# Two-layer pre-activation block: half of a row copy to the DMA queue, loads and inverse transforms reordered, TensorE's loop written out

## What was changed

SyncE now copies the lowest 32 partitions of layer 0's `mid` by DMA (`shift`), where VectorE copied the lower 64; TensorE waits for both. The DMA copies stand in SyncE's program between loads and stores, and the loads of the next images' first chunks move. Two of the four inverse transforms of an image come before layer 1, the other two in it, and ScalarE takes them at other chunks. The second small matmul of the statistics comes straight behind the first. TensorE's program for the 16 images is written out; the other engines keep their loop over pairs of images.

```diff
-INV = (2, 5, 8, 11)
+INV = (-1, -1, 4, 9)
+INV_HI = (1, 2, 7, 12)
...
+        mid_in = [sem(f"mid_in{i}") for i in range(RING)]
...
+        def shifts(k):
+            g0 = GC * (k % RING)
+            i = 1 if k == 0 else 0
+            return [(mid[0][0:32, :, g0 + i:g0 + GC, :], win[0][0:32, :, g0 + i:g0 + GC, :])]
+
         def skews(a, k):
             slot = k % RING
             g0 = GC * slot
-            i = 1 if a == k == 0 else 0
-            r = [(mid[a][0:64, :, g0 + i:g0 + GC, :], win[a][0:64, :, g0 + i:g0 + GC, :])]
+            r = [(mid[1][0:64, :, g0:g0 + GC, :], win[1][0:64, :, g0:g0 + GC, :])] if a else []
...
                 if m < 2:
                     wait(sp, xe_in[m], 64 * b)
                     step_over()
-                    wait(sp, o_st[m], 64 * (4 * (b - 2) + 1))
...
+            def shift(b, k):
+                wait(sp, conv[0], 2 * NC * b + 2 * (k - RING + 1))
+                step_over()
+                sp.wait_ge(lo_out, made(0, b, k)[0] + 1)
+                for dst, src in shifts(k):
+                    sp.dma_start(dst, src).then_inc(mid_in[k % RING], 16)
+
             def body(b, par, more, inverts):
-                load(b, par, NC // 2 - 1)
+                for m in (6, 7):
+                    load(b, par, m)
+                shift(b, 7)
+                if more:
+                    for m in range(2):
+                        load(b + 1, 1 - par, m)
+                shift(b, 8)
                 if inverts:
                     sp.wait_ge(inv_ps, IP * (b + 2))
                     load_modes(sp, b + 2)
-                sp.wait_ge(skewed[0], NC * b + NC)
+                for k in range(9, NC):
+                    shift(b, k)
+                sp.wait_ge(conv[0], 2 * NC * b + 2 * (NC - RING) + 1)
                 sp.dma_start(mid[0][0:32, :, 0:1, :], win[0][96:128, :, GR - 1:GR, :]).then_inc(below0, 16)
+                if more:
+                    for k in range(EC):
+                        shift(b + 1, k)
                 for m in range(NC // 2):
                     store(b, par, m)
-                    if inverts and m in (1, 2):
-                        load(b + 2, par, m - 1)
-                    if more and m > 2:
+                    if more and 3 <= m < 7:
                         load(b + 1, 1 - par, m - 1)
+                    if more and m >= 5:
+                        shift(b + 1, m - 1)
...
@@ ScalarE, layer 1
-                    if inverts and k - 3 in INV:
-                        invert(b + 2, INV.index(k - 3), par)
+                    if inverts and k in INV_HI:
+                        invert(b + 2, INV_HI.index(k), par)
@@ VectorE, behind the statistics, for k in range(RING - 1)
                     skew(1, b, k)
+                    if inverts and k:
+                        invert(b + 2, k - 1, par)
@@ TensorE
                 if k < NC:
                     pe.wait_ge(skewed[a], NC * b + k + 1)
+                if a == 0 and k < NC:
+                    pe.wait_ge(mid_in[k % RING], 16 * (NC // RING * b + k // RING + 1))
...
                     layer0(b + 1, p, 1 - par)
-                    if p in (1, 2):
-                        mean(b, p - 1)
+                    if p == 1:
+                        mean(b, 0)
+                        mean(b, 1)
...
+                if inverts:
+                    invert(b + 2, 0)
+                    invert(b + 2, 1)
                 for p in range(2 * NC):
                     layer1(b, p)
...
-            turns(pe, body)
+            for b in range(B):
+                body(b, b % 2, b < B - 1, b < B - 2)
```

More of the change, by code:

```diff
@@ L844, in body @@
                     load_modes(sp, b + 2)
-                sp.wait_ge(skewed[0], NC * b + NC)
+                for k in range(9, NC):
+                    shift(b, k)
+                sp.wait_ge(conv[0], 2 * NC * b + 2 * (NC - RING) + 1)
                 sp.dma_start(mid[0][0:32, :, 0:1, :], win[0][96:128, :, GR - 1:GR, :]).then_inc(below0, 16)
+                if more:
+                    for k in range(EC):
+                        shift(b + 1, k)
                 for m in range(NC // 2):
                     store(b, par, m)
-                    if inverts and m in (1, 2):
-                        load(b + 2, par, m - 1)
-                    if more and m > 2:
+                    if more and 3 <= m < 7:
                         load(b + 1, 1 - par, m - 1)
+                    if more and m >= 5:
+                        shift(b + 1, m - 1)
             load(0, 0, 2)
             load(0, 0, 3)
+            shift(0, 0)
+            shift(0, 1)
             sp.wait_ge(inv_ps, IP)
             load_modes(sp, 1)
[L859 to L862, removed]
+            load(0, 0, 4)
+            load(0, 0, 5)
+            for k in range(2, 7):
+                shift(0, k)
             turns(sp, body)
```

## What the kernel has to compute

```python
def combi(x):                       # layer 0, on gn(x)
    feats = concat([x, x[h+1] - x[h], x[w+1] - x[w]])         # differences, zero at the edge
    diff = einsum('bchw,oc->bohw', feats, conv_w) + conv_b
    xf = rfft2(x)                   # only 32 x 32 modes of the top and of the bottom are kept
    out_ft = top modes * w1, bottom modes * w2, summed over input channels
    return diff + irfft2(out_ft)
x = x + combi(gn(x))
x = x + conv3x3(gn(x)) + bias       # layer 1
```

## The kernel as it stood

| | before |
|---|---|
| time, median of 3 | 3539.17 us |
| profiled execution | 3537.35 us, span 3535.5 us |
| PE, PEld busy | 2824.3 us (80%), 1775.0 us (50%) |
| DVE, ACT, POOL busy | 2897.7 us (82%), 2132.8 us (60%), 1652.0 us (47%) |
| DMA, mean | 128 GB/s, q1 52.8% of 16 engines |
| DVE copies to `mid` (L1000) | 1152 of 822 ns mean, 935.9 us |

### Profiler output for the unedited kernel

The page is one execution under the profiler, slowest core; times in us unless marked ns, Lnnn a source line. Parts: engine busy times, 40 slices in busy tenths (PEclk is TensorE's granted clock), DMA queues, the critical chain, the costliest instruction groups (busy, mean ns, idle before and its releaser), DMA issues.

```text
span 3535.5 us, 100423 instructions
## 1 busy us (share of the span) xinstructions
PE 2824.3 (80%) x40520; PEld 1775.0 (50%) x40520; DVE 2897.7 (82%) x5744; ACT 2132.8 (60%) x2593; POOL 1652.0 (47%) x648
## 2 busy tenths in 40 slices
PE   3767767743338999898898999889889989899897
PEld 3766666642213545545454554545455454545545
DVE  7999999945459788988889798887979888888875
ACT  5888888858726555555455555545555554555544
POOL 4777777730044444444444444434444443444533
PEclk9777677775569999999999999999999999999998
DMA  6666666636571728355372826436282644628154
GB/s 197 203 201 203 197 199 200 208 62 129 119 128 29 161 51 186 71 129 119 81 168 44 187 66 134 112 89 151 61 187 52 148 109 92 137 63 192 42 128 97
DMA packets 491724, 453.34 MB, mean 128 GB/s; under 512 B 45141, under 2 KB 488917, under 8 KB 491222
## 3 DMA queue, kind: packets, MB, share of 16 engines
q1 hardware_dynamic: 491222, 446.36, 52.8%
HBM read 294.73 MB, written 142.61 MB: 124 GB/s over the span
## 4 chain that ended last, share of the span: by engine, by line
issue 30%; POOL 23%; PE 8%; DVE 7%; ACT 1%; DMA 1%; SPq 0%; POOLq 0%; ACTq 0%; DVEq 0%
POOL im_win L873 23%; PE ps L1156 5%; DVE im_mid L1000 3%; DVE im_x L985 1%; DVE im_bs L992 1%; PE ps L1137 1%; PE ps L1129 1%; PE ps L1121 1%; DMA im_x<-in_x_dram 1%; PE ps L1172 0%; DVE im_gi L971 0%; ACT im_win L917 0%; DVE im_xe L985 0%; POOLq L872 0%; ACT im_hn L914 0%
## 5 line engine op out<-in xcount | busy, mean ns | idle before, releaser
L873 POOL TENSOR_TENSOR im_win<-im_hn,im_win 128x1024 f16<-128x1024 f32 (+1 forms) x512 | 1101.6, 2154 | 1405.5 <-ACT im_win L917 1396.9
L1156 PE MATMUL ps<-im_mid,im_lw 128*32 128x512 f16 x9792 | 1092.6, 382 | 175.1 <-DVE im_mid L1000 140.3
L1000 DVE COPY im_mid<-im_win 64x2080 f16<-64x2080 f16 (+2 forms) x1152 | 935.9, 822 | 195.9 <-POOL im_win L873 187.8
L1156 PE MATMUL ps<-im_win,im_lw 128*32 128x512 f16 x9216 | 1085.3, 396 | 0.0
L1156 PEld LDWEIGHTS ps<-im_mid,im_lw 128*32 128x32 f16 x9792 | 667.5, 99 | 585.6 <-DVE im_mid L1000 170.4
L258 POOL TENSOR_TENSOR sp_lo<-sp_xt,sp_hi 128x2048 f16<-128x2048 f32 x128 | 522.1, 4079 | 225.6 <-DVE sp_hi L411 187.6
L917 ACT CAST im_win<-im_hn 128x1024 f16<-128x1024 f32 (+1 forms) x512 | 536.9, 1049 | 16.2
L908 ACT ACTIVATE im_hn<-im_x,im_scc 128x1024 f32<-128x1024 f32 x192 | 238.7, 1243 | 500.3 <-PE ps L1137 360.1
L985 DVE SCALAR_TENSOR_TENSOR im_x<-ps,im_q,im_x 128x1024 f32<-128x1024 f32 x384 | 492.7, 1283 | 54.7 <-PE ps L1156 43.5
L1156 PEld LDWEIGHTS ps<-im_win,im_lw 128*32 128x32 f16 x9216 | 467.2, 100 | 3.3
L1137 PE MATMUL ps<-im_win,im_lw 128*64 128x512 f16 x1536 | 436.8, 393 | 9.1 <-DVE im_mid L1000 9.1
(11 more groups left out here) (128 smaller groups left out, 3663.5 us busy)
## 6 DMA issues: line engine op xcount, KB each, us to landing
sp_xt<-in_x_dram SPq DMA_DIRECT2D x128, 1024.0 KB, 5.9
im_x<-in_x_dram SPq DMA_DIRECT2D x384, 256.0 KB, 5.2
out_dram<-im_x SPq DMA_DIRECT2D x384, 256.0 KB, 4.5
im_xe<-in_x_dram SPq DMA_DIRECT2D x128, 256.0 KB, 5.3
out_dram<-im_xe SPq DMA_DIRECT2D x128, 256.0 KB, 3.9
modes<-sp_xi SPq DMA_DIRECT2D x256, 32.0 KB, 4.2
modes_scratch<-mx_g SPq DMA_DIRECT2D x16, 512.0 KB, 8.4
im_gm<-modes_scratch SPq DMA_DIRECT2D x32, 256.0 KB, 6.4
```

The lines of the kernel that those rows point to most:

```text
L873: nc.gpsimd.tensor_tensor(win[a][:, 1, g0:g0 + GC, X0:X0 + W + 1 - a], hn[h][:, :, 0:W + 1 - a], win[a][:, 0, g0:g0 + GC, X0:X0 + W + 1 - ...
L1000: last = nc.vector.tensor_copy(to, of)
L1156: last = nc.tensor.matmul(ps[32 * j:32 * j + 32, bank, W * at:W * (at + count)], lw1[:, wl, j, dx, :], rhs, start=(dx == wl == xl == at == 0),
```

## Measured

Run time went up by 6.2%.

The changed kernel takes 3757.68 us (median of four, 3753.08 to 3758.32), 218 us more than the 3539.96 us measured beside it: a ratio of 1.0617, with a 95% interval of 1.0599 to 1.0636.

What follows compares the result with a forecast made beforehand. TensorE was taken to set the pace in the image stage, with VectorE nearly as full in layer 0. Sum: 3539 - 75 - 90 - 30 + 120 = 3464, stated as 3470 us, between 3370 and 3600.

Steps and rivals of the forecast that it cites:

- the late copies: Layer 0, DMA copies queued behind bulk loads: chunk 8 arrives 8 to 12 us late per image; 8 us taken, 120 us added.
- gains: TensorE's image stage: 75 us from loop jumps, 90 us from filled waits and statistics, 30 us from layer 1's second half.
- the slower case: Late copies 12 us an image, low clock 2 to 3 us per stop, about 220 us; half the statistics gain fails; 3600 us.
- The written-out program: TensorE's loop jumps: 54 us of issue gaps plus the low clock after each, 75 us together, should go.
- The statistics: Waits for layer 1's first copies and statistics, 182 us: inverses, earlier second matmul and VectorE's lighter load save 90 us.
- a smoother layer 1: Second half of layer 1 runs smoother, saving 30 us more.
- VectorE's relief: Layer 0: VectorE loses a copy of about 0.9 us a chunk and no longer lags at the end; within the 90 us.

## Looking back

### Why the prediction was wrong

**The main cause.** The changed kernel is 218 us slower because the DMA copies of shifted rows for chunks 7 and 8 of layer 0 (two of an image's 16 chunks of rows) stand in SyncE's program behind 2 MB of loads each. TensorE stood 188 us for these two copies, about 12 us an image, and ran its matmuls for a while at a lower clock after nearly every stop (granted clock 0.50 right behind one of them, 1.00 in the like stretch before). With the same copies and the same loads, but the copies ahead, the kernel took 3505.9 us instead of 3757.7: 252 us less, with TensorE's wait for DMA copies 181 us shorter and its busy time 69 us shorter for the same matmuls. The other parts of the change, together, are worth some 32 us of gain.

The prediction, some 70 us faster than before, rested on a sum of 3464 us, 294 us too low. About 132 us of that are the late copies, charged with 120 us and worth 252; about 163 us are gains, counted as 195 us and worth some 32.

**The late copies, right in kind and mis-sized.** I had only chunk 8's copy arrive late, by 8 to 12 us, and took 8 us for an image, 120 us in all. The runs give 252 us, 16 to 17 us for an image. Three things were wrong or left out:

- I had read that the issues of the loads end when TensorE needs chunk 7 and that the DMA engines are full for some 8 us more, and then charged only chunk 8. But TensorE stood 114 us for chunk 7 and 74 us for chunk 8, together 12 us an image, the upper end of what I gave chunk 8. With only the next image's loads moved from before chunk 8, the kernel took 3662.4 us, 95 us less, and TensorE no longer stood for chunk 8. The larger part, 156 us, is gone only when chunk 7 goes ahead of this image's last loads too, and the modes (the Fourier modes of the next image but one, also loaded by SyncE) ahead of chunk 8.
- The delay has two halves. In one image chunk 8's rows were ready at 2443.35 us and the copy was issued at 2452.79: 9.4 us in SyncE's program, since eight load issues alone took 6.46 us. Then it landed 12.1 us after its issue, where the fastest copy needed 2.2 us. No run takes the two halves apart.
- The low clock after each stop stood only in the slower case of the prediction. It measured 69 us, the busy time that TensorE got back for the same matmuls when the copies went ahead.

To the second half, the late landing, the Trainium skill has a rule that fits ("DMA: Bandwidth & Descriptors", section "Queues, rings and completion order"): the DMAs that SyncE issues go through one ring on each of the 16 DMA engines, and each engine takes descriptors in ring order. This trace agrees: 8.9 to 12.1 us behind the loads, 2.2 at the least, and the wait went from 197.3 to 16.0 us by order alone.

**The written-out program, less than half as large.** I read all issue gaps of TensorE, 54 us, as the loop's jumps, and added 20 us for the clock. Alone, the written-out program gave 31 us (ratio 0.9919, 0.9898 to 0.9939). Only the gaps of 19.4 us at the first matmul of a loop turn were jumps; they went, with 12.4 us of busy time. The 34.7 us at layer 1's matmul were not the loop's: waits for VectorE's copies and "issue" there together made 175.0 us before and 177.6 with the loop written out.

**The statistics, a gain that was a loss.** I expected 6 us an image, 90 us, from inverse transforms that fill TensorE's wait, from the earlier second matmul and from a VectorE that no longer lags, and 30 us more from a smoother layer 1. The inverses and the second matmul alone, in their new places, cost 16 us (3553.5 beside 3537.4). TensorE's waits for the statistics grew from 43 to 63 us, because it now stands for the second matmul; and the wait at layer 1 shrank by only 10 us. In that run's trace ScalarE once stands 4.2 us for an inverse, with layer 1's third chunk behind it, and VectorE, which takes the inverses there too, needs 67 us more for its copies (935.9 to 1002.9). The idle time was filled on one engine and handed on by two others.

**VectorE's relief, smaller than counted.** I counted a copy of 0.9 us less per chunk on VectorE, 230 us for the 256 copies that went. From before to after the copies' time fell only from 936 to 903 us, but the moved inverses hide part of it. Beside a kernel with the same inverses, and with VectorE's full copy, it fell from 998 to 907 us: 91 us. Those left became longer: the 128 shortest took 289 ns each with the full copy and 480 ns beside the DMA copies. In the kernel's time the DMA copy in a good place brought 18 us: 3505.9 us with it, 3523.5 with VectorE's full copy and the modes ahead. These two runs also differ in where the loads stand, so the 18 us are not the copy's alone.

**The slower case** that the prediction named is the one that happened, in its first part: late copies at 12 us an image and a low clock after each stop, 220 us in all; the runs gave 12 us an image and 252 us in all. It set 3600 us because some 150 us of gains still stood against it, and these measured some 32 us.

### What to carry to other kernels

A small, urgent DMA on the queue of bulk traffic was here as late as the bytes and the issues ahead of it made it. Before such a copy is added, write down for each one the time at which its consumer needs it and the megabytes that stand ahead of it, and put the copy first. A wait that is filled with work is a gain only if every engine that the work passes through has room at the same point; look at the consumer's consumer. And an "issue" gap is not the program's own until a run shows that it goes away.

### What the runs showed of the hardware that was not expected

VectorE's copies and GpSimd's subtraction do not run beside each other here. VectorE in the kernel after, beside the making of two chunks of one image:

```profile
2437.05 0.70 DVE L1027 COPY im_mid<-im_win 64x2080 f16<-64x2080 f16 x1
2440.84 2.66 DVE L1027 COPY im_mid<-im_win 64x1560 f16<-64x1560 f16 x2
```

With GpSimd idle the like pair of copies (one of 1560 and one of 520 elements) took 0.77 us, at 2336.64 us of the same run:

```profile
2336.64 0.77 DVE L1027 COPY im_mid<-im_win 64x1560 f16<-64x1560 f16 x2
```

GpSimd ran from 2440.98 to 2443.35 us, and the pair of copies ended at 2443.50, just behind it. At 2437.05 both engines started together, the copy took 0.70 us, and it was GpSimd that took 2.65 us instead of the 2.07 of its undisturbed run. Whichever is first holds the other up. The Trainium skill states this as an exclusive lock on a shared port pair, held for the whole instruction by whichever engine was first, where a VectorE copy runs in a mode that uses both port pairs ("SBUF — State Buffer", section "Who interferes with whom"). These rows agree with the lock; in which mode the copies ran, none of them shows. That the lock is also why the copies that were left became longer is read from the traces; no run was made for it.
